# The plain copy of the block exchange: one ScalarE copy, or two GpSimd products with ones

## The chip, the cores and the metric

The kernel runs on one core of a Trainium2 chip. The metric is the time of one execution on the device in microseconds. The engines of the core that matter here are TensorE (PE in the profile: matmuls; PEld: its weight loads), VectorE (DVE), ScalarE (ACT), GpSimd (POOL) and SyncE (SP, which issues all DMAs of the kernel).

## The reference, cut to what matters

128 graphs of 64 nodes with 512 features go through two residual layers, each closed by a layer norm without gain:

```python
x = layernorm(x + (adj * adj) @ x + bias)              # per graph
z_l = x W_lang^T ; z_g = x W_grav^T ; v = x W_V^T
A_l = max(zn zn^T, 0) * not_eye                        # zn: rows of z_l over their norms
d2  = sq + sq^T - 2 z_g z_g^T                          # squared distances of the rows of z_g
A_g = exp(-d2 / (2 sigma^2)) * not_eye
K   = w * rows_to_one(A_l * adj) + (1 - w) * rows_to_one(A_g * adj)
x = layernorm(x + (K v) W_O^T)
```

Both products of a matrix with its own transpose are symmetric. The kernel computes, per graph and side ("lang" and "grav"), a 64x64 matrix T whose sum with its transpose is the Gram matrix. The lines of the change lie in the making of T + T^T. From the grav half of T its diagonal is taken off first, so that the sum is minus the squared distance.

## The kernel before, in words

**Tiling.** The 128 graphs are taken in 16 groups of 8. A group is 512 rows; tiles are [128 partitions, 4 pairs, 512]. Group 0 is handled by the function `opening` of each engine, groups 1 to 12 by a loop whose body holds two iterations (one per parity of the buffers), groups 13, 14 and 15 by iterations written out with less and less work for later groups; `back` closes the last group. Each engine has its own order of calls, written out by hand, and the engines meet only by semaphores; there is no planner. One iteration works on four groups at once: `g` (the projections, T and the kernel matrix), `before` (attention, second layer norm, store), `nxt` (first layer norm and split of the rows into two float16 parts), `split` and `third` (scaling and splitting of the input).

**TensorE per iteration.** `mix` (first layer of `nxt`), `project(0..2)`, `diagonal_blocks`, `mix`, `project(4..6)` (L535), the turned kernel matrix (`kernel_t`, L643), `diagonal_blocks`, `attend` of `before`, `values(0)`, `gram` (T into the bank `ps_t`, L602), `values(1)`, `values(2)`, `third_norm` (L497, needs `xsum`), `values(3)`, `spread` (L634, needs `r_sb`). `project(5)` waits for the first `p_lo` of its group, because it reuses the bank that `p_lo` reads.

**The block exchange.** T lies in `t_sb`, [128, 512]: two graphs across the partitions (64 rows each), and 8 blocks of 64 columns, lang and grav (side 0 and side 1) in turn. VectorE's transpose instruction turns squares of 32x32 in place; a transpose of 64x64 also has to swap the off-diagonal squares. The order around it:

- ScalarE `t_copy` (L842): `ps_t` to `t_sb`, signals `t_ready`.
- GpSimd `t_diagonal` (L1574): T times the unit matrix; VectorE `diagonals` (L1118) sums it, then `shifted` (L1128) takes the diagonal off side 1 of `t_sb` in place, then `squared_norms` (`nsq`, L1122).
- ScalarE `keep_blocks` (L847): all of `t_sb` to `z_sb`, after `shifted`; then `swap_blocks` (L856): four copies of 32 partitions that put the off-diagonal squares of `t_sb` into `z_sb` crosswise.
- VectorE `turned` (L1134): transposition of `z_sb` into `s_sb`, after all copies; `symmetric_sums` (L1139): `s_sb` + `t_sb`.
- GpSimd `inverse_norm` (`rr`, L1580) and `norm_factors` (`rk`, L1586) from `nsq`; VectorE `diagonal_matrices` (`r_sb`, L1143) from `rr`.

**What is near them in the queues.** On ScalarE in a loop iteration: `t_copy`, `u_high(0)`, `o_squares` 0 and 1, `u_high(1)`, `keep_blocks`, `swap_blocks`, `u_high(2)`, `o_squares` 2 and 3, `u_high(3)`, `exponent`, `x_high(3)`, `normalise` 0 to 3 (L881), and in the next iteration `x_scaled(0)`, `x_high(0)`. On GpSimd: `t_diagonal`, `out_offset` (L1550, needs the row means of `before`), `inverse_norm`, `norm_factors`, `x_scale`, `x_back`, `ln2` (L1554, L1556, L1559: needs all `o_squares`, gives `nmr2` to `normalise`), `x_low(3)`; in the next iteration the first factors of the layer norm, then `x_low(0)` (L1533). On VectorE in the next iteration: two rows of `add_bias` and their statistics, `gravities`, `row_sums`, `degr` (L1168), `degm`, `dinv`, `cfac` (L1181), two row scalings of `y` (L1097), `scale_rows`, `sum_sides` (`ks_sb`, L1189), then the `p_lo` (L1112). In the last group VectorE makes `t_diag` itself, and the second pair of row means comes after `shifted`. There ScalarE's order is `t_copy`, `o_squares` 0 and 1, `keep_blocks`, `u_high(0)`, `swap_blocks`, `o_squares` 2 and 3. VectorE's last row block waits for the store of the group before. In the opening ScalarE has `keep_blocks` ahead of `u_high(1)`, and VectorE makes `xsum` (L1071) right behind the symmetric sum.

Of the kernel before, what the change touches and what calls it, by code (L numbers as in the profile page):

```python
# [25 lines left out]
ALU = mybir.AluOpType  # L26
ACT = mybir.ActivationFunctionType
# [31 lines left out]
def resnorm_graph_kernel(nc, x, adj, bias, w_lang, w_grav, w_v, w_o, gate, log_sigma, out):  # L59
# [20 lines left out]
    with ctx:  # L80
# [724 lines left out]
        def _(act):  # L805
# [35 lines left out]
                    act.wait_ge(s_ready, g.prev().count(1, 1))  # L841
                act.activation(t_sb[:, :], ps_t[:, :], ACT.Copy).then_inc(t_ready, 1)  # L842

            def keep_blocks(g):

                act.wait_ge(shifted_ready, g.count(1, 1))
                act.activation(z_sb[:, :], t_sb[:, :], ACT.Copy).then_inc(z_ready, 1)  # L847

            def swap_blocks(g):

                act.wait_ge(z_ready, g.count(5, 1))
                halves = [tile[:, :].rearrange("p (b c j) -> p c b j", b=GB, c=2) for tile in (z_sb, t_sb)]
                for q in range(2):
                    for c in range(2):
                        rows, others = (slice(q * N + i * 32, q * N + i * 32 + 32) for i in (c, 1 - c))
                        act.activation(halves[0][rows, 1 - c, :, :], halves[1][others, c, :, :], ACT.Copy).then_inc(z_ready, 1)  # L856
# [40 lines left out]
            def opening(g, nxt, split, third):  # L897
                for p in range(PAIRS):
                    x_squares(split, p)
                m_high(0)  # L900
                p_high(g, 0, True)
                p_high(g, 1, True)
                p_high(g, 2, True)
                m_high(1)
                p_high(g, 3, True)
                h_high(nxt, 0)
                h_high(nxt, 1)
                for p in range(PAIRS):
                    x_scaled(split, p)
                for j in range(4, 8):  # L910
                    p_high(g, j, True)
                h_high(nxt, 2)
                h_high(nxt, 3)
                for p in range(PAIRS):
                    x_high(split, p)
                t_copy(g, True)
                u_high(g, 0)
                x_squares(third, 0)
                x_squares(third, 1)
                keep_blocks(g)  # L920
                u_high(g, 1)
                swap_blocks(g)
                x_squares(third, 2)
                x_squares(third, 3)
                u_high(g, 2)
                u_high(g, 3)
                exponent(g)

            def iteration(g, has_prev, has_next, has_split, has_square):
# [32 lines left out]
                if has_next:  # L962
                    if has_square:
                        x_squares(third, 1)
                        x_squares(third, 2)
                        x_squares(third, 3)
                    h_high(nxt, 2)
                    if has_split:
                        x_scaled(split, 3)
                    h_high(nxt, 3)  # L970
                    t_copy(g, False)
                    u_high(g, 0)
                    o_squares(before, 0)
                    o_squares(before, 1)
                    u_high(g, 1)
                    keep_blocks(g)
                    swap_blocks(g)
                    u_high(g, 2)
                    o_squares(before, 2)
                    o_squares(before, 3)  # L980
                    u_high(g, 3)
                    exponent(g)
                    if has_split:
                        x_high(split, 3)
                    normalise(before, 0)
                    normalise(before, 1)
                    normalise(before, 2)
                    normalise(before, 3)
                else:
                    t_copy(g, False)  # L990
                    o_squares(before, 0)
                    o_squares(before, 1)
                    keep_blocks(g)
                    u_high(g, 0)
                    swap_blocks(g)
                    o_squares(before, 2)
                    o_squares(before, 3)
                    exponent(g)
                    normalise(before, 0)
                    u_high(g, 1)  # L1000
                    normalise(before, 1)
                    normalise(before, 2)
                    u_high(g, 2)
# [49 lines left out]
        def _(dve):  # L1053
# [76 lines left out]

            def turned(g):

                dve.wait_ge(z_ready, g.count(5, 5))
                dve.transpose(out=s_sb[:, :], in_=z_sb[:, :]).then_inc(turned_ready, 1)  # L1134

            def symmetric_sums(g):
# [385 lines left out]
        def _(pool):  # L1522
# [49 lines left out]
            def t_diagonal(g):  # L1572
                pool.wait_ge(t_ready, g.count(1, 1))
                pool.tensor_tensor(by_batch(t_diag), by_batch(t_sb), over_blocks(eye2),  # L1574
                                   ALU.mult).then_inc(tdiag_ready, 1)

            def inverse_norm(g):

                pool.wait_ge(nsq_ready, g.count(1, 1))
# [8 lines left out]
            def opening(g, nxt, split, third):  # L1588
# [8 lines left out]
                h_low(nxt, 2)  # L1597
                h_low(nxt, 3)
                t_diagonal(g)
                x_low(split, 0)  # L1600
                inverse_norm(g)
                norm_factors(g, True)
                x_low(split, 1)
                x_scale(third)
                x_back(third)
# [3 lines left out]
            def iteration(g, has_prev, has_next, has_split, has_square):  # L1609
# [18 lines left out]
                if has_next:  # L1628
                    h_low(nxt, 2)
                    h_low(nxt, 3)  # L1630
                    t_diagonal(g)
                out_offset(before)
                inverse_norm(g)
                norm_factors(g, False)
                if has_square:
# [57 lines left out]
```

## Time and profile before

| what | value |
|---|---|
| median of three runs | 533.2 us (531.09 to 535.6) |
| the profiled execution | 529.03 us, span 527.2 us |
| TensorE busy | 508.5 us, 96% |
| VectorE busy | 434.7 us, 82% |
| ScalarE busy | 408.3 us, 77% |
| GpSimd busy | 256.1 us, 49% |

The span is the time from the first to the last instruction of the profiled execution; the 1.8 us around it are start and end of the program. Busy is the time in which an engine ran instructions, whatever waited for them. Percentages are of the span. In the timeline views below a row holds the start in us from the beginning of the span, the duration in us (of all instructions of the row together where the row ends in x2 or more), the engine, the line of the kernel, the operation, the tiles (written <- read), their shapes, the count, and in brackets the idle time before it and what ended that.

### The profile page before, as it was taken

The numbers are of one execution on the slowest core, as the hardware profiler recorded it, in microseconds if no ns is written. First come the engines' busy times: TensorE is split into PE (matmuls) and PEld (weight loads), VectorE is DVE, ScalarE is ACT, GpSimd is POOL, SyncE is SP. The second block draws the span as 40 slices with busy tenths as digits, with TensorE's granted clock in tenths as the row PEclk, the third lists the DMA queues.
The fourth block names the chain that finished last, engine by engine and source line by source line (L and its number), as shares of the span: only waits on it lengthen the run. The fifth ranks groups of instructions, "written<-read, shape, count | busy, mean of one in ns | idle before, by whom it ended". The sixth has DMA issues, their size and how long they took to land.

```text
span 527.2 us, 16064 instructions
## 1 busy us (share of the span) xinstructions
PE 508.5 (96%) x6065; PEld 283.0 (54%) x6065; DVE 434.7 (82%) x1012; ACT 408.3 (77%) x843; POOL 256.1 (49%) x342
## 2 busy tenths in 40 slices
PE   9999979999999999999999999999999999989993
PEld 7544535546464645556464646455564646455651
DVE  1677669798898979898989989797989899797674
ACT  1679757878979898888889798988888896838382
POOL 0344545545465555655554655546555546334021
PEclk9999999999999999999999999999999999999998
DMA  8995554584756658575747566585757554726204
GB/s 219 308 165 125 130 123 80 158 185 103 229 98 207 141 161 198 169 189 147 194 112 215 108 208 141 166 192 169 189 146 198 118 165 64 229 42 172 81 1 160
DMA packets 99885, 81.78 MB, mean 155 GB/s; under 512 B 72976, under 2 KB 77328, under 8 KB 97936
## 3 DMA queue, kind: packets, MB, share of 16 engines
q1 hardware_dynamic: 99856, 81.39, 61.0%
q8 instruction: 19, 0.31, 0.3%
q14 instruction: 10, 0.08, 0.1%
HBM read 21.27 MB, written 16.78 MB: 72 GB/s over the span
## 4 chain that ended last, share of the span: by engine, by line
PE 66%; DVE 12%; DMA 8%; ACT 5%; SPq 4%; issue 2%; POOL 2%; DVEq 0%; POOLq 0%; ACTq 0%
PE proj L581 16%; PE proj L535 12%; PE ps_t L602 6%; PE ps_k L581 6%; PE proj L547 5%; PE ps_k L535 4%; PE front L486 3%; DVE p_lo L1112 3%; DMA h<-y 2%; SPq L380 2%; PE ps_k L547 2%; DMA o<-in_L_gnn_W_O 2%; PE proj L792 2%; DMA x_in<-in_x 2%; DVE stats L1084 2%
## 5 line engine op out<-in xcount | busy, mean ns | idle before, releaser
L1533 POOL TENSOR_TENSOR x_lo<-x_in,x_hi 128x512 f16<-128x512 f32 x60 | 70.6, 1178 | 50.4 <-ACT x_hi L821 50.1
L1538 POOL TENSOR_TENSOR h_lo<-y,h_hi 128x512 f16<-128x512 f32 x60 | 70.7, 1199 | 39.1 <-ACT h_hi L825 39.1
L581 PE MATMUL proj<-m_hi,ht_hi 128*64 128x512 f16 x384 | 73.8, 380 | 0.0
L581 PE MATMUL proj<-m_lo,ht_hi 128*64 128x512 f16 x384 | 73.7, 379 | 0.0
L581 PE MATMUL proj<-m_hi,ht_lo 128*64 128x512 f16 x384 | 73.7, 379 | 0.0
L547 PE MATMUL proj<-ht_turn,l_turn 64*64 64x512 f16 x432 | 70.2, 379 | 0.0
L831 ACT ACTIVATE p_hi<-proj 128x512 f16<-128x512 f32 x96 | 51.5, 595 | 18.3 <-PE proj L547 18.3
L1112 DVE TENSOR_TENSOR p_lo<-proj,p_hi 128x512 f16<-128x512 f32 x96 | 60.2, 682 | 2.6 <-ACT p_hi L831 2.6
L881 ACT ACTIVATE o<-o,nmr,rstd 128x512 f32<-128x512 f32 x60 | 44.1, 803 | 3.6 <-POOL nmr L1559 2.9
L1065 DVE SCALAR_TENSOR_TENSOR y<-front,xinv,bias_b 128x512 f32<-128x512 f32 x60 | 43.3, 743 | 2.3 <-DMA h<-y 2.1
L602 PE MATMUL ps_t<-p_hi,ht_hi 128*64 128x128 f16 x512 | 43.9, 219 | 0.2 <-DVE o L1197 0.2
L602 PE MATMUL ps_t<-p_lo,ht_hi 128*64 128x128 f16 x512 | 43.8, 219 | 0.0
L602 PE MATMUL ps_t<-p_hi,ht_lo 128*64 128x128 f16 x512 | 43.8, 219 | 0.0
L876 ACT ACTIVATE o_square<-o,omean 128x512 bf16<-128x512 f32 x60 | 42.7, 717 | 0.4
L815 ACT ACTIVATE x_in<-x_in,xscale 128x512 f32<-128x512 f32 x60 | 42.7, 718 | 0.0
L1084 DVE BATCH_NORM_STATS2 stats<-y 128x6 f32<-128x512 f32 x64 | 42.3, 683 | 0.0
L825 ACT ACTIVATE h_hi<-y 128x512 f16<-128x512 f32 x60 | 36.1, 634 | 8.0 <-DVE y L1097 7.8
L1544 POOL TENSOR_TENSOR ve<-mv,eps_ln 128x2 f32<-128x2 f32 x32 | 7.3, 229 | 70.0 <-DVE mv L1091 70.0
L810 ACT ACTIVATE x_square<-x_in 128x512 bf16<-128x512 f32 x60 | 37.3, 632 | 2.5 <-DMA x_in<-in_x 1.9
L821 ACT ACTIVATE x_hi<-x_in 128x512 f16<-128x512 f32 x60 | 37.4, 628 | 0.8
L535 PE MATMUL proj<-ht_hi,l_lang_lo 128*128 128x512 f16 x96 | 36.4, 379 | 0.2 <-DMA ht_turn<-ht_lo 0.2
L535 PE MATMUL proj<-ht_hi,l_lang_hi 128*128 128x512 f16 x96 | 36.6, 381 | 0.0
(280 smaller groups left out, 1664.0 us busy)
## 6 DMA issues: line engine op xcount, KB each, us to landing
x_in<-in_x SPq DMA_DIRECT2D x32, 512.0 KB, 7.8
h<-y SPq DMA_DIRECT2D x15, 1024.0 KB, 5.4
out<-o SPq DMA_DIRECT2D x15, 1024.0 KB, 5.2
ht_turn<-ht_hi SPq DMA_DIRECT2D x16, 192.0 KB, 5.0
ht_turn<-ht_lo SPq DMA_DIRECT2D x16, 192.0 KB, 3.2
ht_turn<-ht_hi SPq DMA_DIRECT2D x16, 128.0 KB, 5.1
ht_turn<-ht_lo SPq DMA_DIRECT2D x16, 128.0 KB, 4.1
w_raw_lang<-in_L_gnn_W_lang SPq DMA_DIRECT2D x4, 256.0 KB, 3.5
```

The lines of the kernel that those rows point to most:

```text
L535: pe.matmul(unit_bank[j][:, :], a[s][:, blk(k, c), :], b[g.parity][:, k, :], start=(n == 0), stop=False, skip_group_check=True)
L547: return pe.matmul(unit_bank[4 * side + c][cols, :], w, x, start=start, stop=True, skip_group_check=True)
L581: mm = pe.matmul(value_bank[p][q * N:(q + 1) * N, :], a[g.parity][:, k, rows:rows + N], b[:, k, :], start=(n == 0), stop=(n == len(passes) ...
L602: mm = pe.matmul(ps_t[q * N:(q + 1) * N, p * P:(p + 1) * P], t[g.parity][:, c, b * N:(b + 1) * N], a[:, c, b, :, :].rearrange("p s n -> p ...
L815: act.activation(x_in[g.parity][:, p, :], x_in[g.parity][:, p, :], ACT.Copy, scale=xscale[g.parity][:, 0:1]).then_inc(xscaled_ready, 1)
L831: act.activation(p_hi[:, j % 4, :, j // 4, :], by_batch(unit_bank[j]), ACT.Copy).then_inc(phi_ready, 1)
L881: act.activation(o[:, p, :], o[:, p, :], ACT.Identity, scale=rstd2[:, p:p + 1], bias=nmr2[:, p:p + 1]).then_inc(out_ready, 1)
L1065: dve.scalar_tensor_tensor(out=y[:, MIXED[p], :], in0=front[p % 2][:, :], scalar=xinv[g.parity][:, 0:1], in1=bias_b[:, :], op0=ALU.mult, o ...
L1084: dve.bn_stats(stats1[:, MIXED[p], :], y[:, MIXED[p], :]).then_inc(stats1_ready, 1)
L1112: dve.tensor_tensor(p_lo[:, j % 4, :, j // 4, :], by_batch(unit_bank[j]), p_hi[:, j % 4, :, j // 4, :], ALU.subtract).then_inc(plo_ready, 1)
L1533: pool.tensor_tensor(x_lo[:, p, :], x_in[g.parity][:, p, :], x_hi[:, p, :], ALU.subtract).then_inc(xlo_ready, 1)
L1538: pool.tensor_tensor(h_lo[:, MIXED[n], :], rows[:, MIXED[n], :], h_hi[:, MIXED[n], :], ALU.subtract).then_inc(hlo_ready, 1)
```

## The change

The one ScalarE copy of all of `t_sb` to `z_sb` is gone. GpSimd makes the same values with two products with ones, each 128x256: side 0 as soon as T is in `t_sb` (`keep_plain`), side 1 after the diagonal is off (`keep_shifted`). `swap_blocks` waits for both, and the counts of `z_ready` go from 5 to 6 per group. On GpSimd's queue `keep_plain` stands behind `t_diagonal`. `keep_shifted` stands, in the opening, right behind `keep_plain`, and `x_low(0)` moves from ahead of `inverse_norm` to behind `norm_factors`; in all other groups it stands behind `out_offset` and ahead of `inverse_norm`. On ScalarE nothing else moves.

```diff
-            def keep_blocks(g):
-
-                act.wait_ge(shifted_ready, g.count(1, 1))
-                act.activation(z_sb[:, :], t_sb[:, :], ACT.Copy).then_inc(z_ready, 1)
-
             def swap_blocks(g):
 
-                act.wait_ge(z_ready, g.count(5, 1))
+                act.wait_ge(shifted_ready, g.count(1, 1))
+                act.wait_ge(z_ready, g.count(6, 2))
...
             def turned(g):
 
-                dve.wait_ge(z_ready, g.count(5, 5))
+                dve.wait_ge(z_ready, g.count(6, 6))
...
+            def keep_plain(g):
+
+                pool.wait_ge(t_ready, g.count(1, 1))
+                pool.tensor_tensor(of_side(z_sb, 0), of_side(t_sb, 0),
+                                   ones[:, 0:N].unsqueeze(1).to_broadcast([P, PAIRS, N]), ALU.mult).then_inc(z_ready, 1)
+
+            def keep_shifted(g):
+
+                pool.wait_ge(shifted_ready, g.count(1, 1))
+                pool.tensor_tensor(of_side(z_sb, 1), of_side(t_sb, 1),
+                                   ones[:, 0:N].unsqueeze(1).to_broadcast([P, PAIRS, N]), ALU.mult).then_inc(z_ready, 1)
...
                 t_diagonal(g)
-                x_low(split, 0)
+                keep_plain(g)
+                keep_shifted(g)
                 inverse_norm(g)
                 norm_factors(g, True)
+                x_low(split, 0)
                 x_low(split, 1)
...
                     t_diagonal(g)
+                keep_plain(g)
                 out_offset(before)
+                keep_shifted(g)
                 inverse_norm(g)
```

The calls `keep_blocks(g)` are taken out of the opening and of the two iterations of ScalarE, and nothing is put in their place.

## Rows read from the trace of the kernel before

**Rows 1.** The page's busy time, share of the span and instructions by engine.

```profile
PE 508.5 (96%) x6065; PEld 283.0 (54%) x6065; DVE 434.7 (82%) x1012; ACT 408.3 (77%) x843; POOL 256.1 (49%) x342
```

**Rows 2.** Waits of TensorE: line, awaited work: us in total, times, longest.

```profile
PE front L497 <- DVE xsum L1071: 3.3, 1, 3.3
PE proj L535 <- DVE p_lo L1112: 2.9, 4, 1.5
```

**Rows 3.** Timeline of ScalarE in one steady group.

```profile
245.37 0.63 ACT L847 ACTIVATE z_sb<-t_sb 128x512 f32<-128x512 f32 x1
246.03 1.73 ACT L856 ACTIVATE z_sb<-t_sb 32x256 f32<-32x256 f32 x4
...
251.71 2.93 ACT L881 ACTIVATE o<-o,nmr,rstd 128x512 f32<-128x512 f32 x4 [0.18 <-POOL nmr L1559]
```

**Rows 4.** Timeline of GpSimd in the same group and the next.

```profile
242.89 1.27 POOL L1574 TENSOR_TENSOR t_diag<-t_sb,eye 128x512 f32<-128x512 f32 x1 [0.42 <-ACT t_sb L842]
244.12 0.20 POOL L1550 TENSOR_TENSOR offset<-omean,root_d 128x4 f32<-128x4 f32 x1
245.56 1.01 POOL L1580 TENSOR_TENSOR rr<-nsq,minus_half 128x4 f32<-128x4 f32 x1 [1.24 <-DVE nsq L1122]
...
250.01 0.20 POOL L1554 TENSOR_TENSOR ve<-ovar,eps_ln 128x4 f32<-128x4 f32 x1 [1.52 <-ACT o_square L876]
...
255.99 1.16 POOL L1533 TENSOR_TENSOR x_lo<-x_in,x_hi 128x512 f16<-128x512 f32 x1 [0.30 <-ACT x_hi L821]
```

**Rows 5.** VectorE there; then line 1181 over the span: ns min/median/max; busy us, mean.

```profile
244.92 0.42 DVE L1128 TENSOR_TENSOR t_sb<-t_sb,diag 128x256 f32<-128x256 f32 x1
...
256.33 0.83 DVE L1181 TENSOR_TENSOR cfac<-dinv,rk 128x8 f32<-128x8 f32 x1
...
L1181 DVE TENSOR_TENSOR cfac<-dinv,rk x16: 166/770/896, 81.5 to 511.1; 128x8 f32<-128x8 f32 x16
...
L1181 DVE TENSOR_TENSOR cfac<-dinv,rk 128x8 f32<-128x8 f32 x16 | 9.1, 567 | 0.6
```

**Rows 6.** TensorE at `project(5)` in two groups, and at `spread` in one.

```profile
230.77 0.10 PEld L535 LDWEIGHTS proj<-ht_hi,l_grav_hi 128*128 128x128 f16 x1 [0.27 <-DVE p_lo L1112]
230.83 0.38 PE L535 MATMUL proj<-ht_hi,l_grav_hi 128*128 128x512 f16 x1
...
249.91 0.43 PE L634 MATMUL ps_v<-r_sb,w_spread 64*64 64x256 f32 x2
...
259.80 0.10 PEld L535 LDWEIGHTS proj<-ht_hi,l_grav_hi 128*128 128x128 f16 x1 [0.34 <-DVE p_lo L1112]
```

**Rows 7.** Timeline of GpSimd and VectorE in group 13's `sum_sides`.

```profile
462.26 2.46 POOL L1538 TENSOR_TENSOR h_lo<-y,h_hi 128x512 f16<-128x512 f32 x2 [2.18 <-ACT h_hi L825]
...
462.44 1.26 DVE L1189 TENSOR_TENSOR ks_sb<-c_sb 128x256 f32<-128x256 f32 x1
```

**Rows 8.** Timeline of the opening: VectorE, and GpSimd's `rk`.

```profile
66.16 0.65 DVE L1128 TENSOR_TENSOR t_sb<-t_sb,diag 128x256 f32<-128x256 f32 x1
...
68.08 0.43 DVE L1143 TENSOR_TENSOR r_sb<-eye,rr 128x256 f32<-128x256 f32 x1 [0.54 <-POOL rr L1580]
68.42 0.69 DVE L1102 TENSOR_TENSOR uv<-proj,uv 128x512 f16<-128x512 f32 x1
69.74 0.71 DVE L1134 STREAM_TRANSPOSE s_sb<-z_sb 128x512 f32<-128x512 f32 x1 [0.64 <-ACT z_sb L856]
70.49 0.69 DVE L1139 TENSOR_TENSOR s_sb<-s_sb,t_sb 128x512 f32<-128x512 f32 x1
...
68.19 0.38 POOL L1586 TENSOR_TENSOR rk<-rr,kt_scale 128x8 f32<-128x8 f32 x1
```

**Rows 9.** The last group: timeline of GpSimd and ScalarE, and the chain of waits.

```profile
505.11 0.20 POOL L1550 TENSOR_TENSOR offset<-omean,root_d 128x4 f32<-128x4 f32 x1 [19.99 <-DVE omean L1205]
...
505.19 1.73 ACT L856 ACTIVATE z_sb<-t_sb 32x256 f32<-32x256 f32 x4
...
514.50 5.63 DMA out<-o
```

More of the change, by code:

```diff
@@ L842, in t_copy, with swap_blocks @@
                 act.activation(t_sb[:, :], ps_t[:, :], ACT.Copy).then_inc(t_ready, 1)
-            def keep_blocks(g):
+            def swap_blocks(g):
                 act.wait_ge(shifted_ready, g.count(1, 1))
-                act.activation(z_sb[:, :], t_sb[:, :], ACT.Copy).then_inc(z_ready, 1)
-            def swap_blocks(g):
-                act.wait_ge(z_ready, g.count(5, 1))
+                act.wait_ge(z_ready, g.count(6, 2))
                 halves = [tile[:, :].rearrange("p (b c j) -> p c b j", b=GB, c=2) for tile in (z_sb, t_sb)]
@@ L919, in opening @@
                 x_squares(third, 1)
-                keep_blocks(g)
                 u_high(g, 1)
@@ L975, in iteration @@
                     u_high(g, 1)
-                    keep_blocks(g)
                     swap_blocks(g)
@@ L992, in iteration @@
                     o_squares(before, 1)
-                    keep_blocks(g)
                     u_high(g, 0)
```

## The prediction

> **What bounds the kernel now.** Read first the busy shares: TensorE is busy for 508.5 of 527.2 us [rows 1], so whatever ScalarE or GpSimd gain or lose counts only where TensorE waits. Then the waits of TensorE [rows 2]: the two that vector work ends and that matter are one of 3.3 us for `xsum` in the opening, and 2.9 us over four waits for `p_lo`. The change edits the block exchange, whose waits are not in that list, so next comes the timeline of one steady group, engine by engine [rows 3 to 5].
>
> ScalarE makes the plain copy at 245.37 and the four swapped blocks at 246.03 [rows 3]. Behind them on its queue stand two `o_squares`; their sums go to GpSimd at 250.01 [rows 4], from there comes the scale for the four `normalise` at 251.71 [rows 3], and behind those, without a gap, `x_scaled(0)` and `x_high(0)`. `x_high(0)` releases GpSimd's `x_low(0)` at 255.99 [rows 4]. Here the trace shows something that the code does not: VectorE's `cfac`, 8 elements wide, takes 0.83 us and ends at 257.16, as `x_low(0)` does (255.99 + 1.16) [rows 4, 5]. Its shortest case is 0.17 us. Over the 16 groups it costs 9.1 us, 6.4 more than 16 x 0.17, which at some 0.65 each is ten held groups [rows 5]. Another case: `ks_sb`, 0.42 us when free, takes 1.26 beside an `h_lo` of GpSimd [rows 7]. So a product of VectorE with both inputs in SBUF stands still while GpSimd works on a product, and then still has most of its own stream to do.
>
> After `cfac` VectorE runs without a gap to the first `p_lo`, and the weight load of `project(5)`, at 259.80, is released by it [rows 6]. TensorE lost next to nothing there; in the group before, the load came at 230.77 and its matmul at 230.83, a spare of 0.06 us [rows 6]. That is the point on which the forecast turns: **between the swap and TensorE lies a chain with 0 to 0.06 us of slack**, in ten groups.
>
> **The price of a new product.** No row shows GpSimd with 128x256 f32. The nearest is `t_diag`, same operation and type at 128x512 with a broadcast factor: 1.27 us [rows 4]; the smallest, 128x4, takes 0.20 [rows 4]. A straight line gives 0.20 + (1.27 - 0.20) x 252/508 = 0.73 us; call it d. Ends: 0.60 (if half of `t_diag`, 0.64, less the overlap of one instruction with the next, since 244.12 - 242.89 is 1.23 and not 1.27) and 1.27 (if the width did not matter). I take 0.73, as both ends of the line are of this operation.
>
> **Steady groups.** Removed: one ScalarE copy, 0.63 us. Added: two products of 0.73 on GpSimd. `keep_plain` follows `t_diag` at 244.12 and ends at 244.85; VectorE's `shifted` starts at 244.92 [rows 5], so with 0.73 it isn't held. `out_offset` comes behind it, 0.20 long; its result is needed only for `nmr2`, over 6 us later: no cost. `keep_shifted` waits for `shifted`, which ends at 245.34; GpSimd picked up `rr` 0.08 after its releaser, so it starts at about 245.41 and ends at 246.14, and the swap, some 0.04 later, starts at 246.18 instead of 246.03: **0.15 us late** (in general d less 0.58). ScalarE's saved 0.63 us turns into a wait for GpSimd. `inverse_norm` goes from 245.56 to 246.14, and `r_sb`, made in 0.43 us right behind it, is there by 247.7; TensorE takes it up at 249.91 [rows 6]: nothing. The 0.15 travels through `o_squares`, `nmr2`, `normalise`, `x_high(0)` and `x_low(0)` to the end of `cfac`, and so to `project(5)`: 0.15 less a mean slack of 0.03, ten times: **+1.2 us**. Of DMAs the step issues none; SP's store and the reload behind it wait for `normalise` and start 0.15 later. Where a later `h<-y` hangs on such a reload, up to another 0.15: **+0.15**.
>
> One bound on the start: VectorE's 4-wide `nsq` runs just before 245.56, where `rr` waits for it [rows 4], so over the moment at which `keep_shifted` would begin. If the two exclude each other, `keep_shifted` begins some 0.07 later. The Trainium skill, "SBUF — State Buffer", section "Who interferes with whom", says that VectorE's scalar operations in their two-port modes and GpSimd shut each other out, the first to issue holding the pair; by it the sum would be 0.7 us more. Rows 4, 5 and 7 agree with the exclusion, but for products; none shows a scalar operation such as `nsq` against a product.
>
> **The opening.** TensorE waits for `xsum`, right behind `s_sb` (the symmetric sum, 70.49 [rows 8]). Now: `x_low(0)` no longer lies beside `shifted` (0.65 us there, 0.42 free [rows 8, 5]), so that ends at 66.58; `keep_shifted` 66.65 to 67.38; swap at 67.42 instead of after 67.98, a gain. But `inverse_norm` now ends at 68.39, `r_sb` starts at 68.43 instead of 68.08, and VectorE comes through `r_sb` (0.34 to the next start), `u_low(1)` (0.61) and the transposition (0.75) to the sum at about 70.15, 0.35 earlier [rows 8]. Meanwhile `x_low(0)` and `x_low(1)`, pushed behind the norm factors, run from about 68.9 (68.39, the step to `rk` and its 0.38) to 71.2 (twice 1.15). The sum has both inputs in SBUF, is held until 71.2, and its 512 elements then still take some 0.5: end 71.7 against 71.18. **+0.5 us**; were it not held, -0.3.
>
> **The last group.** GpSimd's queue is the trap. `out_offset` stands ahead of `keep_shifted`, and here the means come late: it starts at 505.11 [rows 9]. `keep_shifted` starts at 505.31 at the latest, 1.3 us after its data, ends at 506.0, and the swap starts at 506.04, not 505.19 [rows 9]. `o_squares`, `nmr2`, `normalise(3)`, the store of 5.63 us issued at 514.50 and the last row block that waits for it all follow [rows 9]: **+0.85 us** (0.7 to 1.4).
>
> **Sum:** 1.2 + 0.15 + 0.5 + 0.85 = 2.7 us on this execution's 529.03, whose span is 527.2. It lies 4.2 us under the median of the three runs shown; a shift by waits carries over, so 533.2 + 2.7 = 535.9 us, slower by 0.5%.
>
> **Rivals.**
> *A, the exchange costs nothing* (20%): TensorE has more slack than I read, or d is nearer 0.6. For: most groups have no recorded stall. Against: the load at 259.80 is released by `p_lo`. Then only opening and end stay, -0.3 to +1.4: 532.9 to 534.6, central 533.8.
> *B, slower by over 1%* (14%): the place is the meeting of `x_low(0)` with what follows `cfac`. From a delay of 0.35 us (d of 0.93) on, `x_low(0)` starts after 256.33, `cfac` is free, and the next row scalings (`y`, from about 256.4) are held instead, to about 257.5 against 257.09: 0.4 later, and more if the second is held as well. Ten times 0.4 is 4, with opening 0.5, reload 0.4 and end 1.1: 6.0, 539.2 us. Against: the width should count.
> *C, faster* (4%): `x_low(0)` slips behind the VectorE products altogether and the held time is gone. TensorE can give back only its stalls, 2.9 for `p_lo` [rows 2]: at best 530 to 532, with the last group's delay paid; 531.5.
> *My forecast* (62%): a small loss, 534.6 to 537.5.
>
> **Numbers.** About 1% (5.3 us) is what a measurement tells from no change. Range 532.0 to 540.0: from A and the upper half of C to B. Slower by over 1% (above 538.5): 14%; faster by over 1%: 2%, as all stalls of [rows 2] but the opening's are too short; within 1%: 84%.
>
> **What would show it.** `keep_shifted` near 0.73 us; the swap waiting for GpSimd in every group, 0.15 later against `t_copy`; `cfac` longer or shifted with `x_low(0)`; ten new TensorE stalls of 0.1 us before `project(5)`; the wait for `xsum` at 3.8; the last swap 0.85 us later. Wrong if a product takes over 0.9 us, if stalls appear in other lines, or if `cfac` isn't moved by `x_low(0)`.

## The result: half a per cent slower, and the profile after

The changed kernel takes 534.3 us in the median of 20 runs, against 531.29 for 20 runs of the kernel before, run beside it. The ratio of the two is **1.0046 [1.0026, 1.0066]**, so about 2.4 us, and 1.4 to 3.5 us by its interval; the two medians themselves lie 3.0 us apart. That is slower by more than the measurement's uncertainty and less than 1%, as forecast. The profiled execution took 533.74 us, its span is 531.6.

The page's first lines, and the waits of TensorE that answer to [rows 1] and [rows 2] (line, awaited work: us in total, times, longest):

```profile
PE 510.2 (96%) x6065; PEld 282.8 (53%) x6065; DVE 435.6 (82%) x1012; ACT 397.7 (75%) x827; POOL 278.2 (52%) x374
...
PE front L497 <- DVE xsum L1064: 3.7, 1, 3.7
PE proj L535 <- DVE p_lo L1105: 3.0, 4, 1.7
PE ps_v L634 <- DVE r_sb L1136: 1.1, 1, 1.1
```

ScalarE lost its 16 copies and about 10 us of work, and GpSimd gained 32 products and 22 us. Neither number is the result. That is in the list of waits only in part: `xsum` went from 3.3 to 3.7, and the wait for `r_sb`, one of 0.4 us before, is now 1.1. The wait for `p_lo` seems unchanged, and yet the steady groups together lost more than the opening or the end: their stalls are too short for this list. They show in the starts of `t_copy` (group 0 is the opening), here of groups 3 to 6 and 12 of the kernel after, and then of groups 3 and 12 of the kernel before:

```profile
156.59 0.60 ACT L842 ACTIVATE t_sb<-ps_t 128x512 f32<-128x512 f32 x1 [1.01 <-PE ps_t L602]
185.64 0.60 ACT L842 ACTIVATE t_sb<-ps_t 128x512 f32<-128x512 f32 x1 [0.87 <-PE ps_t L602]
214.76 0.60 ACT L842 ACTIVATE t_sb<-ps_t 128x512 f32<-128x512 f32 x1 [1.01 <-PE ps_t L602]
243.80 0.60 ACT L842 ACTIVATE t_sb<-ps_t 128x512 f32<-128x512 f32 x1 [0.85 <-PE ps_t L602]
...
418.30 0.60 ACT L842 ACTIVATE t_sb<-ps_t 128x512 f32<-128x512 f32 x1 [0.88 <-PE ps_t L602]
...
155.31 0.60 ACT L842 ACTIVATE t_sb<-ps_t 128x512 f32<-128x512 f32 x1 [1.01 <-PE ps_t L602]
416.07 0.60 ACT L842 ACTIVATE t_sb<-ps_t 128x512 f32<-128x512 f32 x1 [0.98 <-PE ps_t L602]
```

The groups are 29.05 and 29.12 us long in turn; nine of them take 418.30 - 156.59 = 261.71 us. Before, it is 416.07 - 155.31 = 260.76 us, every group 28.97 or 28.98. So nine groups lost 0.95 us. With the tenth (29.04 became 29.18) it is 1.09.

**One steady group, engine by engine** (answering to [rows 3 to 5]; timeline, GpSimd first, then ScalarE and VectorE):

```profile
245.71 0.72 POOL L1573 TENSOR_TENSOR z_sb<-t_sb,ones 128x256 f32<-128x256 f32 x1
246.39 0.20 POOL L1543 TENSOR_TENSOR offset<-omean,root_d 128x4 f32<-128x4 f32 x1
247.01 0.73 POOL L1579 TENSOR_TENSOR z_sb<-t_sb,ones 128x256 f32<-128x256 f32 x1 [0.41 <-DVE t_sb L1121]
...
247.77 0.42 ACT L852 ACTIVATE z_sb<-t_sb 32x256 f32<-32x256 f32 x1 [0.78 <-POOL z_sb L1579]
...
257.71 1.16 POOL L1526 TENSOR_TENSOR x_lo<-x_in,x_hi 128x512 f16<-128x512 f32 x1 [0.44 <-ACT x_hi L821]
...
246.50 0.42 DVE L1121 TENSOR_TENSOR t_sb<-t_sb,diag 128x256 f32<-128x256 f32 x1
246.85 0.22 DVE L1115 TENSOR_SCALAR nsq<-diag,eps_nsq 128x4 f32<-128x4 f32 x1
...
257.92 0.97 DVE L1174 TENSOR_TENSOR cfac<-dinv,rk 128x8 f32<-128x8 f32 x1
```

A product takes 0.73 us. The swap starts at 247.77, which is 3.97 after `t_copy` (243.80); before it was 3.82 (3.81 in the group of [rows 3], 246.03 less its `t_copy` at 242.22). It is **0.15 later**, and stands behind GpSimd in all 16 groups. `x_low(0)` at 257.71 lies as much later, relative to the group, and `cfac`, which starts where it did, is held longer: 0.97 us where [rows 5] has 0.83 (in the other kind of group 0.90 for 0.77). It ends when `x_low(0)` ends, plus 0.02.

The small stall is here, in TensorE's own timeline (matmul, the load that `p_lo` releases, the next matmul):

```profile
261.17 0.38 PE L535 MATMUL ps_k<-ht_hi,l_grav_lo 128*128 128x512 f16 x1
261.52 0.10 PEld L535 LDWEIGHTS proj<-ht_hi,l_grav_hi 128*128 128x128 f16 x1 [0.47 <-DVE p_lo L1105]
261.53 0.39 PE L535 MATMUL proj<-ht_hi,l_grav_hi 128*128 128x512 f16 x1
```

Matmuls start every 0.22 us here (others of this stretch: 260.73, 260.95, 261.17). This one starts 0.36 after its forerunner, at once behind its load. That is 0.14 us lost, against [rows 6], where the load had 0.06 to spare in one group.

**The opening** (answering to [rows 8]) and **the last group** (answering to [rows 9]):

```profile
68.67 0.43 DVE L1136 TENSOR_TENSOR r_sb<-eye,rr 128x256 f32<-128x256 f32 x1 [1.09 <-POOL rr L1585]
69.12 2.26 POOL L1526 TENSOR_TENSOR x_lo<-x_in,x_hi 128x512 f16<-128x512 f32 x2
70.35 1.58 DVE L1132 TENSOR_TENSOR s_sb<-s_sb,t_sb 128x512 f32<-128x512 f32 x1
72.06 0.19 PE L497 MATMUL front<-xsum,ones 128*64 128x1 bf16 x2 [3.73 <-DVE xsum L1064]
...
505.36 1.24 POOL L1573 TENSOR_TENSOR z_sb<-t_sb,ones 128x256 f32<-128x256 f32 x1 [16.83 <-ACT t_sb L842]
508.27 0.20 POOL L1543 TENSOR_TENSOR offset<-omean,root_d 128x4 f32<-128x4 f32 x1 [1.67 <-DVE omean L1198]
508.43 0.73 POOL L1579 TENSOR_TENSOR z_sb<-t_sb,ones 128x256 f32<-128x256 f32 x1
509.24 1.73 ACT L852 ACTIVATE z_sb<-t_sb 32x256 f32<-32x256 f32 x4 [1.37 <-POOL z_sb L1579]
510.63 0.65 PE L634 MATMUL ps_v<-r_sb,w_spread 64*64 64x256 f32 x4 [1.13 <-DVE r_sb L1136]
518.42 6.10 DMA out<-o
```

The sum over 512 elements takes 1.58 us for 0.69: it is held while `x_low(0)` and `x_low(1)` run (to 69.12 + 2.26 = 71.38), and then takes 0.55 more. TensorE waits 3.73 us for `xsum` instead of 3.26. In the last group `keep_shifted` stands behind `out_offset`, whose means come at 508.2, and the swap comes 4.55 us after `t_copy` (504.69) instead of 3.67: 0.88 later. Of this 0.75 reaches the store, which is issued 13.73 us after that `t_copy` (518.42), and before 12.98 (514.50 less 501.52); the second pair of traces shows the same two numbers. The swap's mate `r_sb`, behind `keep_shifted` on GpSimd, now makes TensorE wait 1.13 us.

**The balance of the two traces.** Opening 0.47, ten steady groups 1.09, last swap 0.88: 2.44 us, beside the 2.4 of the ratio. That they agree so well is partly luck, since the interval runs from 1.4 to 3.5 us. The middle term is read from the periods themselves, and it repeats. Of the last term 0.75 reaches the store. The first is not shown to reach the total: the period from group 0 to group 1, in which it would have to show, was 32.25 and 33.61 us in two traces of before and 32.72 and 34.11 in two of the changed kernel, so it varies by 1.4 us within one kernel.

The spans of the two traces shown differ by 4.4. The other 2.0 are 0.27 at the first `t_copy`, 0.54 in the second and third period (for the second, see the reload below), 0.84 in one late group, which waits for a reload (31.49 us long for 30.65), and some 0.3 behind the last swap, where the store took 6.10 us for the 5.63 of [rows 9]. Traces of one kernel vary by as much: the same late group took 31.50 us and the store 5.98 in a second trace of before, 29.49 and 6.37 in one of after.

### The profile page after: what moved, and what is told of

The parts are those of the page before. It is cut to its first block, busy times and chain, and to the rows that moved or that the text cites. A ratio compares the mean times of both kernels' runs of the same rounds, so it can differ in the third digit from the quotient of the medians.

```text
span 531.6 us, 16090 instructions
## 1 busy us (share of the span) xinstructions
PE 510.2 (96%) x6065; PEld 282.8 (53%) x6065; DVE 435.6 (82%) x1012; ACT 397.7 (75%) x827; POOL 278.2 (52%) x374
## 3 DMA queue, kind: packets, MB, share of 16 engines
HBM read 21.27 MB, written 16.78 MB: 72 GB/s over the span
## 4 chain that ended last, share of the span: by engine, by line
PE 65%; DVE 12%; DMA 8%; ACT 4%; POOL 3%; issue 3%; SPq 3%; DVEq 0%; POOLq 0%; ACTq 0%
PE proj L581 16%; PE proj L535 12%; PE ps_t L602 6%; PE ps_k L581 6%; PE proj L547 5%; PE ps_k L535 4%; PE front L486 3%; DMA h<-y 3%; DVE p_lo L1105 2%; DMA o<-in_L_gnn_W_O 2%; PE ps_k L547 2%; PE proj L792 2%; DMA x_in<-in_x 2%; DVE stats L1077 2%; PE front L673 1%
## 5 line engine op out<-in xcount | busy, mean ns | idle before, releaser
L852 ACT ACTIVATE z_sb<-t_sb 32x256 f32<-32x256 f32 x64 | 26.5, 414 | 14.7 <-POOL z_sb L1579 13.6
```

## Experiments

Twelve runs were made, in three sets, ten of them of edited kernels; each is compared with the kernel before on the same chip. "Period" is `t_copy` to `t_copy` in the steady groups, and "swap" the time from `t_copy` to the swap.

### The changed kernel a second time

No edit.

> The changed kernel once more, for a second trace. Both theories: ratio to before 1.003 to 1.006; steady groups 29.05 and 29.12 us apart (t_copy to t_copy). What it tells apart is the part that repeats (opening +0.5, ten groups +0.1, last swap 0.9 later) from what is chance of the DMAs: I expect the 0.8 us that group 14 was longer, and the store of the last group that took 6.1 instead of 5.6 us, to come out differently by 0.3 us or more.

533.06 us, ratio 1.0029 [1.0002, 1.0056]. Periods 29.05 and 29.13, swap 3.97, wait for `xsum` 3.74, last swap 4.56: the terms repeat to 0.01 us, while the store at the end (6.37 for 6.10) and one late group (29.49 for 31.49, waiting for a reload) do not. So a comparison of terms is worth more than one of spans.

### The last group: the offset behind the norm

```diff
                 keep_plain(g)
-                out_offset(before)
                 keep_shifted(g)
                 inverse_norm(g)
+                out_offset(before)
```

> Changed kernel with keep_shifted and inverse_norm ahead of out_offset on GpSimd. Theory (the last group loses because keep_shifted stands behind an out_offset whose means come late): the last swap starts about 3.3 us after its t_copy instead of 4.55, TensorE's wait for r_sb (1.1 us) goes to under 0.3, and the total is 1.2 us less than the changed kernel's; steady groups stay at 29.05 to 29.12. Rival (the last group's loss is the store DMA, 6.1 against 5.6 us): the swap comes earlier but the end does not.

532.86 us, 1.0024 [0.9995, 1.0052]. The last swap comes 3.40 us after `t_copy`, before it was 4.55, and the wait for `r_sb` is gone (GpSimd, ScalarE and the store that ends the chain of waits):

```profile
509.40 0.73 POOL L1579 TENSOR_TENSOR z_sb<-t_sb,ones 128x256 f32<-128x256 f32 x1 [0.67 <-DVE t_sb L1121]
510.22 0.85 ACT L852 ACTIVATE z_sb<-t_sb 32x256 f32<-32x256 f32 x2 [0.21 <-POOL z_sb L1579]
...
519.39 5.19 DMA out<-o
```

`keep_shifted` starts when `shifted` ends, and the store is issued 12.57 us after that `t_copy` (506.82) instead of 13.73, 1.16 earlier. The queue position was the cause of the late swap in that group. From `t_copy` to the end of the span it is 24.9 us instead of 26.9, but 0.9 of that is the store itself, 5.19 us long for 6.10, which varies from trace to trace. The periods stayed 29.05 and 29.14. The total gained only 0.2 us against the changed kernel of the same set, where 1.2 had been expected; with intervals 3 us wide on both ratios it neither shows nor denies the 1.2 us.

### GpSimd's next products out of the way of `cfac`

```diff
                     ln1(nxt, 0)
+                if has_next:
+                    h_low(nxt, 0)
+                    h_low(nxt, 1)
                 if has_split:
                     x_low(split, 0)
                     x_low(split, 1)
                 if has_next:
-                    h_low(nxt, 0)
-                    h_low(nxt, 1)
                     ln1(nxt, 1)
```

> Changed kernel with x_low(0) and x_low(1) behind the first two h_low of the same iteration, so that no GpSimd product lies beside cfac or degr. Theory (the delay of the swap reaches TensorE only through x_low(0), which holds cfac): cfac 0.17 us in all groups, steady groups 28.97 us apart although the swap is still 0.15 late, total 1 to 2 us less than the changed kernel's. Rival (the delay reaches TensorE through ScalarE's own queue, by normalise to p_high): cfac is short, but the groups stay at 29.08.

531.15 us, 1.0002 [0.9971, 1.0032]. This is the experiment that decides about the steady groups, since the swap is as late as in the changed kernel (247.54 against `t_copy` at 243.57) and only the meeting with `cfac` is taken away:

```profile
243.57 0.60 ACT L842 ACTIVATE t_sb<-ps_t 128x512 f32<-128x512 f32 x1 [0.80 <-PE ps_t L602]
247.54 1.73 ACT L852 ACTIVATE z_sb<-t_sb 32x256 f32<-32x256 f32 x4 [0.78 <-POOL z_sb L1579]
257.68 0.17 DVE L1174 TENSOR_TENSOR cfac<-dinv,rk 128x8 f32<-128x8 f32 x1
257.77 0.54 DVE L1090 TENSOR_SCALAR y<-y,mv,rstd 128x512 f32<-128x512 f32 x1
272.54 0.60 ACT L842 ACTIVATE t_sb<-ps_t 128x512 f32<-128x512 f32 x1 [0.96 <-PE ps_t L602]
```

`cfac` takes 0.17 us in every group, and the period is 28.96 and 28.97 again: the loss of the steady groups is gone. The total would not decide it. The same move also makes the third period 28.97 us, which without it was 29.1 to 30.0 in the versions of the changed kernel, and it does so in the kernel before as well (29.76 to 28.97, below). Against that kernel with the move, at 0.995, the changed kernel with the move is still some 0.5% slower; the opening and the last group, which the move leaves alone, account for 1.2 to 1.4 us of these 2.8, and the intervals allow for the rest.

### The opening: `x_low(1)` behind the sum

```diff
                 x_low(split, 0)
+                pool.wait_ge(s_ready, g.count(1, 1))
                 x_low(split, 1)
```

> Changed kernel; in the opening alone GpSimd waits for the symmetric sum before x_low(1). Theory (the sum, both inputs in SBUF, is held by x_low(1)): the sum takes 0.69 us instead of 1.58, TensorE's wait for xsum goes from 3.7 to about 2.8 us, total 0.9 less than the changed kernel's. Rival (xsum waits for the squares of ScalarE, and the long sum is only its shadow): the wait stays at 3.3 or more.

532.14 us, 1.0034 [1.0, 1.0068]. The sum runs free and the wait for `xsum` falls to 2.84 us, 0.9 less than in the changed kernel and 0.4 less than before the change:

```profile
70.41 1.15 POOL L1526 TENSOR_TENSOR x_lo<-x_in,x_hi 128x512 f16<-128x512 f32 x1
71.64 0.69 DVE L1132 TENSOR_TENSOR s_sb<-s_sb,t_sb 128x512 f32<-128x512 f32 x1
72.46 0.19 PE L497 MATMUL front<-xsum,ones 128*64 128x1 bf16 x2 [2.84 <-DVE xsum L1064]
```

The mechanism is shown. That it reaches the total is not: the ratio is no lower than the 1.0029 of the changed kernel in the same set, where 0.9 us less had been expected, and the intervals of the two overlap almost wholly.

### The kernel before a second time

> The kernel before once more, for a second trace. Both theories: ratio 1.000 within its interval; steady groups 28.97 us apart. It shows how far the DMA-bound places (groups 1 to 3, 14, the last store) vary by themselves: I expect up to 0.5 us in each.

531.63 us, 0.9999 [0.9971, 1.0028]. Periods 28.96 and 29.00, nine of them 260.82 us, wait for `xsum` 3.26, last swap 3.68.

### The kernel before with the same move

The diff is that of the move above, in the kernel before.

```diff
+                    h_low(nxt, 0)
+                    h_low(nxt, 1)
                 if has_split:
                     x_low(split, 0)
...
-                    h_low(nxt, 0)
-                    h_low(nxt, 1)
```

> Kernel before with x_low(0) and x_low(1) behind the first two h_low. Theory (TensorE is only just in time behind p_lo, and its own work is 28.97 us a group): steady groups stay at 28.97 since TensorE has nothing to give back there, p_lo comes 0.65 us before it is needed, the stalls of groups 1 to 3 for p_lo (0.2, 0.6, 0.6 us) shrink; total 0.5 to 1.5 less than before. Rival (steady groups are bound by VectorE's chain and not by TensorE): they get shorter than 28.9.

528.48 us, **0.995 [0.9924, 0.9977]**: faster than both kernels. The gain is 2.5 us. The period is 28.96 and 28.97, as before, so `cfac` held by 0.6 us cost the kernel before nothing in a steady group: the hold just fits under TensorE's work. The first `p_lo` of the group now starts 16.18 us after `t_copy` instead of 16.78 to 16.84, and the period stays; so 28.97 appears to be TensorE's own pace. What fell is the wait for `p_lo` in groups 1 to 3 (for lines 535 and 602 together from 2.9 us to 2.1). By group 13 the trace is 1.2 us ahead (`t_copy` at 443.95, and at 445.11 and 445.19 in two traces of the kernel before); the rest of the 2.5 I can't assign.

### One half of the copy on each engine

```diff
                 act.wait_ge(shifted_ready, g.count(1, 1))
-                act.activation(z_sb[:, :], t_sb[:, :], ACT.Copy).then_inc(z_ready, 1)
+                act.activation(of_side(z_sb, 1), of_side(t_sb, 1), ACT.Copy).then_inc(z_ready, 1)
...
                 t_diagonal(g)
+                keep_plain(g)
                 x_low(split, 0)
```

GpSimd makes side 0 right behind `t_diagonal`, in all groups, and ScalarE copies side 1 in its old place; the counts of `z_ready` go to 6 as in the change.

> Kernel before, with the plain copy divided: GpSimd makes side 0 right after t_diagonal, ScalarE copies side 1 (128x256) in its old place; all other orders as before. Theory (what counts is when the last part of the plain copy is done): ScalarE's part takes 0.40 us instead of 0.63, the swap starts 0.2 earlier than before in each group, steady groups 28.97, opening and end 0.2 less each; total 0 to 1 less than before. Rival (a GpSimd product beside VectorE costs by itself, wherever it stands): steady groups over 29.03.

534.05 us, 1.0047 [1.0016, 1.0079]: a miss, and the most instructive one. In the steady groups the swap comes 0.21 us *earlier* than before the change (in the opening 0.47 later, 4.97 us after `t_copy` for 4.50), and the periods grow to 29.16 and 29.23, more than in the changed kernel. `cfac` is free everywhere; another operation is not (GpSimd, then VectorE):

```profile
258.91 1.16 POOL L1533 TENSOR_TENSOR x_lo<-x_in,x_hi 128x512 f16<-128x512 f32 x1
...
259.02 1.08 DVE L1172 TENSOR_SCALAR degm<-degr 128x8 f32<-128x8 f32 x1
260.13 0.20 DVE L1176 RECIPROCAL dinv<-degm 128x8 f32<-128x8 f32 x1
260.37 0.17 DVE L1181 TENSOR_TENSOR cfac<-dinv,rk 128x8 f32<-128x8 f32 x1
```

`x_low(0)`, earlier by 0.21, now starts ahead of `degm` (0.17 us when free) and catches that: held from 259.02 to the end of `x_low(0)` at 260.07. The reciprocal and `cfac`, which before were over or under way by then, still have to follow, 0.4 us of chain behind the release. So the release comes earlier than before, and `cfac` still ends later: at 260.54, 15.20 us after its `t_copy` (245.34), where before it was 14.94 (257.16 less 242.22).

### The late product twice

The second product, doubled, goes to a tile that nobody reads.

```diff
+                pool.tensor_tensor(of_side(spare, 1), of_side(t_sb, 1),
+                                   ones[:, 0:N].unsqueeze(1).to_broadcast([P, PAIRS, N]), ALU.mult)
                 pool.tensor_tensor(of_side(z_sb, 1), of_side(t_sb, 1),
```

> Changed kernel with keep_shifted made twice (once into a spare tile), so that the swap comes 0.7 us later still, 0.85 behind the kernel before. Linear theory (TensorE pays the whole delay): steady groups 29.8 us apart, total 9 us more than the changed kernel. Theory with exclusion (x_low(0) then starts after cfac and holds a row scaling of y instead, so the price saturates near 0.45): groups 29.4, total 4 to 6 us more. Rival (no price for the delay, the 0.1 us comes from elsewhere): groups 29.1.

541.17 us, 1.0183 [1.0145, 1.0221]. The swap comes 4.65 us after `t_copy`, 0.83 later than before the change. Groups of 29.55 and 29.83 us alternate (0.57 and 0.85 more than before), between what the two theories gave, and nearer to the linear one. In the one kind `cfac` is held, in the other it slips through and the row scaling of `y` behind it is held, as my rival B had it:

```profile
262.53 1.16 POOL L1527 TENSOR_TENSOR x_lo<-x_in,x_hi 128x512 f16<-128x512 f32 x1 [0.61 <-ACT x_hi L822]
262.56 1.15 DVE L1175 TENSOR_TENSOR cfac<-dinv,rk 128x8 f32<-128x8 f32 x1
...
292.13 0.17 DVE L1175 TENSOR_TENSOR cfac<-dinv,rk 128x8 f32<-128x8 f32 x1
292.22 1.50 DVE L1091 TENSOR_SCALAR y<-y,mv,rstd 128x512 f32<-128x512 f32 x1
292.28 1.16 POOL L1527 TENSOR_TENSOR x_lo<-x_in,x_hi 128x512 f16<-128x512 f32 x1 [0.79 <-ACT x_hi L822]
```

### The halves, with the move

The edit is the one above for the halves, and in it

```diff
+                    h_low(nxt, 0)
+                    h_low(nxt, 1)
                 if has_split:
                     x_low(split, 0)
...
-                    h_low(nxt, 0)
-                    h_low(nxt, 1)
```

> The divided copy (GpSimd side 0, ScalarE side 1), with x_low(0) and x_low(1) behind the first two h_low. With the divided copy alone the groups were 29.2 us apart, and degm took 1.08 instead of 0.17 us beside x_low(0), which had come 0.21 earlier. Theory (that hold is all of the loss): degm 0.17, steady groups 28.97, total 1.5 to 3 us less than with the divided copy alone. Rival (a GpSimd product beside VectorE costs by itself): over 29.05.

530.08 us, 0.9975 [0.9944, 1.0006]. `degm` takes 0.17, the period is 28.96 and 28.97. With `x_low(0)` out of the way of `degm` the whole steady loss of the halves is gone.

### The doubled product, with the move

The edit is the doubled product, and in it

```diff
+                    h_low(nxt, 0)
+                    h_low(nxt, 1)
                 if has_split:
                     x_low(split, 0)
...
-                    h_low(nxt, 0)
-                    h_low(nxt, 1)
```

> keep_shifted made twice, and x_low(0) and x_low(1) behind the first two h_low. Theory (the delay of the swap, 0.85 us here, reaches TensorE only through x_low(0)): cfac and degm 0.17, groups 28.97 us apart instead of 29.69, total 8 to 10 us less than with keep_shifted twice alone. Rival (the swap is near TensorE's path by itself, by the sum, the similarities and y, which came 0.27 later with it): 29.2 to 29.3.

539.17 us, 1.0148 [1.0096, 1.0201], only 2 us less than without the move, where 8 to 10 had been expected. `cfac` takes 0.17 everywhere, and yet nine of the ten steady periods are 29.35 to 29.55 (the last is 28.97; mean 29.38). TensorE stalls elsewhere, at the T matmuls, once in each of the nine. Before it stand, on ScalarE and VectorE:

```profile
272.96 0.63 ACT L811 ACTIVATE x_square<-x_in 128x512 bf16<-128x512 f32 x1 [0.96 <-DMA x_in<-in_x]
274.20 1.89 DVE L1106 TENSOR_TENSOR p_lo<-proj,p_hi 128x512 f16<-128x512 f32 x3 [0.54 <-ACT p_hi L832]
...
276.33 0.25 PE L603 MATMUL ps_t<-p_hi,ht_hi 128*64 128x128 f16 x2 [0.32 <-DVE p_lo L1106]
```

With 0.83 us of delay a second way opens, and it isn't VectorE's. ScalarE waits 0.84 to 1.00 us for the load of the next input; `p_high` stands behind that on its queue, VectorE's `p_lo` waits for `p_high`, and the T matmuls wait for `p_lo`. The load is late because SyncE issues it right behind the store, which waits for `normalise` and so for the swap: it is issued 13.73 us after `t_copy` in this group, and 13.04 in the changed kernel with the move, where ScalarE waits for it only 0.10 to 0.32 us and the period stays 28.97. The stretched periods follow this wait closely: each is 28.51 to 28.55 us plus it. The row scalings do start 0.27 to 0.53 us later too, but the first `p_lo`, at 16.44 to 16.72 us after `t_copy`, is earlier than in the kernel before. So of the two ways recorded ahead of the run neither was the one: the rival's 29.2 to 29.3 came near, by another path.

### The changed kernel with all three mends

```diff
                 x_low(split, 0)
+                pool.wait_ge(s_ready, g.count(1, 1))
                 x_low(split, 1)
...
+                    h_low(nxt, 0)
+                    h_low(nxt, 1)
                 if has_split:
                     x_low(split, 0)
...
-                    h_low(nxt, 0)
-                    h_low(nxt, 1)
...
                 keep_plain(g)
-                out_offset(before)
                 keep_shifted(g)
                 inverse_norm(g)
+                out_offset(before)
```

> Changed kernel with all three mended: keep_shifted and inverse_norm ahead of out_offset, x_low(0) and x_low(1) behind the first two h_low, and x_low(1) of the opening behind the symmetric sum. Theory (opening, x_low(0) and the queue of the last group are all that the change cost): wait for xsum 2.84, groups 28.97, last swap 3.4 behind its t_copy; ratio to before 0.992 to 0.997, 3 us less than the changed kernel. Rival (something else of it costs): ratio over 0.998.

530.08 us, 0.9985 [0.9958, 1.0012]. In the trace each is there: the wait for `xsum` 2.84, periods 28.96 and 28.97, last swap 3.40. By the ratios that is 2.3 to 3.2 us less than the changed kernel, of which the move gives some to the kernel before as well (1.2 us by its trace, 2.5 by its median). It isn't shown to be better than the kernel before, nor as good as that kernel with the move alone. The expected ratio, 0.992 to 0.997, lay below the measured one, which falls where the rival had it (something else of the change costs); the interval holds both, so that is open.

### The kernel before with the move and four reorderings

```diff
                 x_squares(third, 1)
-                keep_blocks(g)
                 u_high(g, 1)
+                keep_blocks(g)
...
                     keep_blocks(g)
-                    u_high(g, 0)
                     swap_blocks(g)
+                    u_high(g, 0)
...
-                x_low(split, 0)
                 inverse_norm(g)
                 norm_factors(g, True)
+                x_low(split, 0)
+                pool.wait_ge(s_ready, g.count(1, 1))
                 x_low(split, 1)
```

The move itself is as above. `x_low(0)` and its wait are lines of the opening.

> Kernel before with its ScalarE copy, x_low(0) and x_low(1) behind the first two h_low; in the opening u_high(1) ahead of the copy, x_low(0) behind the norm factors and x_low(1) behind the symmetric sum; in the last group u_high(0) behind the swap. Theory: wait for xsum 2.5 instead of 3.27 us, groups 28.97, last swap 3.2 behind its t_copy instead of 3.67; ratio to before 0.990 to 0.995. Rival (the last group is bound by the DMAs of the store, not by the swap): the end comes no earlier and the total equals that with x_low moved alone, 0.995.

529.74 us, 0.9973 [0.9938, 1.0009]: a miss, not better than the move alone. The wait for `xsum` is the shortest of all, 2.57 us. In the next group the T matmuls then wait 0.96 us, where in the kernel with the move alone it is 0.46:

```profile
123.55 0.25 PE L602 MATMUL ps_t<-p_hi,ht_hi 128*64 128x128 f16 x2 [0.96 <-DVE p_lo L1112]
```

ScalarE waits there 1.60 us for an input load, and 1.10 with the move alone. That this wait takes back what the opening gained is not shown: the changed kernel, its opening as slow as ever, has a stall of 0.87 us at the same place in its second trace.

In the last group the swap is at 3.19 but `u_high(0)`, now behind it, doesn't bring the last `normalise` forward (8.76 us after `t_copy` instead of 8.62).

### What the set says together

The steady period (mean of ten) against the time of the swap, in us:

| kernel | swap against before | `x_low` in place | what is held | `x_low` moved |
|---|---|---|---|---|
| halves | -0.21 | 29.20 | `degm` 1.02 to 1.15 | 28.97 |
| before | 0 | 28.98 | `cfac` 0.8, hidden | 28.97 |
| changed | +0.15 | 29.09 | `cfac` 0.9 to 1.0 | 28.97 |
| product twice | +0.83 | 29.65 | `cfac` 1.15 or `y` 1.50 | 29.38 |

Delay of the swap is not the price: an earlier swap costs more than the changed kernel's later one. The price is how late VectorE comes through its small chain to the first `p_lo`, and that depends on where in the chain `x_low(0)` falls. Here is that `p_lo` in one group of before and in one of after:

```profile
259.06 1.28 DVE L1112 TENSOR_TENSOR p_lo<-proj,p_hi 128x512 f16<-128x512 f32 x2
...
260.79 1.28 DVE L1105 TENSOR_TENSOR p_lo<-proj,p_hi 128x512 f16<-128x512 f32 x2
```

It starts 16.84 us after `t_copy` before (259.06 less 242.22) and 16.99 after (260.79 less 243.80), and the periods are 28.98 and 29.12. The same start and period are 16.91 and 29.05 in the other kind of changed group, 17.02 and 29.16 or 17.09 and 29.23 with the halves, 17.41 and 29.55 or 17.69 and 29.83 with the product twice: the period is that start plus 12.14 us, to 0.01. With `x_low` moved the start is 16.18, and the period 28.97 all the same. So the kernel before stood exactly at the edge. From somewhere between 0.15 and 0.83 us of delay on, the late input load of the doubled product with the move comes in as a second limit.

## Why the prediction was right, and which steps were off

- **A product takes 0.73 us.** Measured 0.727 in the median of both lines. The straight line between the 4-wide and the 512-wide product of [rows 4] held.
- **The swap is 0.15 us late.** Measured 3.97 for 3.82. `out_offset` costs nothing in a steady group, as said. The bound from `nsq` did not come true: `nsq` ran from 246.85 to 247.07 and `keep_shifted` started at 247.01, 0.09 behind the end of `shifted`. The Trainium skill, "SBUF — State Buffer", "Who interferes with whom", lets `tensor_scalar` of VectorE shut GpSimd out where it runs in a two-port mode. The trace shows no such thing for `nsq`: `keep_shifted` is no longer than `keep_plain` (0.73 and 0.72 us). But the two overlap by 0.06 us only, so this is no test of the rule, and the 0.7 us that the prediction gave by it did not come. For two other scalar operations the runs agree with the page, with VectorE as the one shut out: `degm` took 1.08 for 0.17, and `y` 1.50 for 0.54. `degm` started behind `x_low(0)` (259.02 and 258.91); the row of `y` starts 0.06 ahead of it (292.22 and 292.28), while `cfac`, before `y` on VectorE, runs to 292.30.
- **Ten groups lose 1.2 us by way of `cfac`.** They lost 1.09 (0.11 per group; 0.12 had been forecast). That the way is `x_low(0)` and the held `cfac` is shown by the move, which leaves the swap late and takes the loss away, and by the start of the first `p_lo`, which the periods follow to 0.01 us. The sign that I named for it, ten stalls before `project(5)`, is there, but only in TensorE's timeline; the list of waits does not have them.
- **Reload, 0.15 us: it came, in another place.** The term was for a later `h<-y`. What the traces show is the input load behind the store. In 12 of the 14 traces ScalarE waits for it in group 1, by 0.55 to 1.73 us, and the second period ends 6.3 us after that wait. It was 29.72 us in the mean of the two traces with the halves (swap 0.21 earlier), 29.85 in four with the old swap, 30.07 in six with the swap 0.15 late, and 30.77 in two with the product twice. So some 0.2 us there appear to follow the swap. The third period varies more (30.02 and 29.95 in the changed kernel, 29.57 and 29.12 in it with an edit elsewhere, 29.76 and 29.98 before), and what of it belongs to the change is not settled. Nor does the late group, waiting for a reload, say anything: it came 29.5 to 31.9 us long in fourteen traces without regard to the kernel.
- **The opening, +0.5.** The wait for `xsum` grew by 0.47. The held sum took 1.58 us (1.6 forecast, from 70.15 to 71.7), and releasing it took 0.9 off the wait. No run shows that the 0.47 or the 0.9 reaches the total.
- **The last group, +0.85.** Measured +0.88 for the swap and 0.75 for the store behind it. I didn't see that TensorE would wait for `r_sb`, 1.13 us; the `keep_shifted` in the queue delays it as it does the swap. Nor that `keep_plain` there would take 1.24 us. It cost nothing, since `shifted` was later.
- **The sum.** 2.7 forecast and 2.4 measured. Taken from the runs' median it is 533.2 + 2.7 = 535.9 against 534.3 measured; the three runs shown lay 1.9 above the 531.29 of twenty runs, which is more than the 1.6 between them. In absolute time 534.3 even falls among the 532.9 to 534.6 of rival A and just below the forecast's own 534.6 to 537.5. It is the difference to the kernel before and the periods that speak for the forecast, not the absolute number.
- **The rivals.** A (the exchange costs nothing) fell: the chain from the swap to TensorE has no slack, and ten periods grew. B (the row scalings are held from 0.35 us on) did not come to pass at 0.15. Its mechanism was seen at 0.83, in every other group, at 0.57 us a group where B had 0.4 for its smaller delay; in the groups between, `cfac` was still the one held, at 0.85. C (`x_low(0)` slips behind the products) is what the move does on purpose. In the kernel before it gave 2.5 us; in the changed kernel, for which C had 531.5 us, 531.15 was measured.
- **My theory of the price was too narrow.** I had tied it to delay: later swap, later `cfac`. The halves, 0.21 us earlier and slower, showed that it is a matter of position. The forecast for the halves missed for that reason, and the one for the doubled product with the move because of the late input load. Why the full mend and the last reordering fell short of theirs is not shown.

## What to carry to other kernels

Before work is moved to GpSimd because that engine is half idle, list the VectorE operations that will run beside it and beside every GpSimd product that shifts as a consequence. A row of 8 elements that takes 0.8 us is such a meeting. Look as well at the loads that are issued behind a store: they are late when the store is. Count the stalls in the periods of a loop, not in the list of waits, where ten of 0.1 us do not show. And a queue whose head waits for late data (here `out_offset` in the last group) is cured by one swapped line, if the place is looked at for the last iteration as well as for the steady one.

## What the runs showed of the hardware beyond the forecast

- A held operation shows no idle time in the profile. It is longer itself: `cfac` 0.17 to 1.15 us, `degm` 0.17 to 1.15, `y` 0.54 to 1.50, the sum 0.69 to 1.58. What is left after the release was 0.01 to 0.03 us for 8 elements, 0.55 for the sum's 512 and 0.28 for the 512 of `y` (293.44 to 293.72).
- Operations of VectorE with a single tensor and scalars are held too (`degm`, `y`), not only products of two tensors, which is all that [rows 4, 5, 7] had shown.
- It goes the other way round as well. In the last group VectorE's `t_diag`, which had started first (505.31, 0.69 us), kept GpSimd's `keep_plain` (505.36) for 1.24 us, to 506.60, that is 0.60 after `t_diag` ended:

```profile
505.31 0.69 DVE L1407 TENSOR_TENSOR t_diag<-t_sb,eye 128x512 f32<-128x512 f32 x1 [0.40 <-ACT t_sb L842]
```
